# Decoder block on one core: the order of side work in the finishing loop, statistics before the first choice, and one norm weight multiplied on by GpSimd

## The diff under test

Four things are done. In the first stage VectorE takes the statistics of groups 4 to 6 before `choose(0)` instead of after `factors_of_norms(0)`. In the finishing loop the f16 copy (`take`) is split off `gate` and stands one step later on ScalarE, behind the next silu. The steps of the side work are dealt out anew on VectorE, ScalarE and TensorE. And the shared expert's first norm weight (`gain`) moves from one VectorE instruction of 128x2048 to four GpSimd instructions of 128x512.

```diff
 # first stage, VectorE
                 squares_of(0)
+                for g in range(R // 2, R - 1):
+                    statistics(g)
                 choose(0)
                 factors_of_norms(0)
-                for g in range(R // 2, R):
-                    statistics(g)
+                statistics(R - 1)
 # finishing loop, GpSimd
+                def gain(g):
+                    pool.wait_ge(gains_in, 32)
+                    for j in range(G):
+                        pool.wait_ge(s_xl, g * G + j + 1)
+                        pool.tensor_tensor(u[:, j, :], u[:, j, :], gain_up[:, :], ALU.mult).then_inc(s_u, 1)
...
                             low(f, step)
+                        if step == 6 and live(n):
+                            gain(n)
 # VectorE
-                def gain(g):
-                    dve.wait_ge(s_xl, (g + 1) * G)
-                    dve.wait_ge(gains_in, 32)
-                    dve.tensor_tensor(u[:, :, :], u[:, :, :], gain_up[:, :].unsqueeze(1).to_broadcast([P, G, H]),
-                                      ALU.mult).then_inc(s_u, 1)
...
                                 weighted(w, 1)
+                            if step == 2:
                                 scan(w, 1)
-                            if step == 2:
                                 fill(w, 1)
+                            if step == 3:
                                 weighted(w, 2)
                                 scan(w, 2)
-                            if step == 3:
                                 fill(w, 2)
                                 weighted(w, 3)
-                        if live(w):
-                            if step == 3:
+                            if step == 5:
                                 scan(w, 3)
-                            if step == 4:
+                                fill(w, 3)
+                            if step == 6:
                                 quotient(w, 0)
                                 quotient(w, 1)
-                            if step == 5:
-                                fill(w, 3)
-                            if step in (6, 7):
-                                add(w, step - 6)
-                            if step in (7, 8):
-                                quotient(w, step - 5)
-                            if step == 10:
-                                add(w, 2)
-                        if step in (5, 7) and live(s):
-                            shared_out(s, step - 5)
-                            shared_out(s, step - 4)
-                        if live(n):
+                        if step in (4, 7) and live(s):
+                            shared_out(s, 2 * (step // 7))
+                            shared_out(s, 2 * (step // 7) + 1)
+                        if live(w):
+                            if step == 7:
+                                add(w, 0)
+                                quotient(w, 2)
                             if step == 8:
-                                gain(n)
-                            if step == 9:
-                                factors_up(n)
+                                quotient(w, 3)
+                            if step in (9, 10):
+                                add(w, step - 8)
+                        if step == 9 and live(n):
+                            factors_up(n)
 # ScalarE
                     act.activation(silu[:, b, :], bank(2 * b), ACT.Silu,
                                    scale=p.kd[:, 2:3]).then_inc(silu_ready, 1)
+
+                def take(g, j):
+                    b = j % 2
                     act.wait_ge(h_ready, g * KI + j + 1)
...
                             gate(f, step)
+                            if step:
+                                take(f, step - 1)
...
-                            if step == 2:
+                            if step == 3:
                                 inverses(w, (0, 1))
-                            if step == 5:
+                            if step == 7:
                                 inverses(w, (2, 3))
-                        if step == 0 and live(s):
+                        if step == 1 and live(s):
                             quantise_hidden(s)
-                        if step == 3 and live(s):
+                        if step == 2 and live(s):
                             shared_q2T(s)
-                        if step == 6 and live(n):
+                        if step == 5 and live(n):
                             for j in range(G):
                                 shared_normalise(n, j)
+                    if live(f):
+                        take(f, KI - 1)
 # TensorE
-                            if step in (6, 7):
-                                outputs(w, step - 6)
-                            if step >= 9:
+                            if step >= 7:
                                 outputs(w, step - 7)
                         if live(s):
-                            if step == 3:
+                            if step == 2:
                                 shared_q2T(s)
-                            if step in (5, 7):
-                                shared_down(s, step - 5)
+                            if step in (4, 6):
                                 shared_down(s, step - 4)
+                                shared_down(s, step - 3)
```

More of the change, by code:

```diff
@@ L1255, in factors_up @@
                     k = Chain(dve, s_f1, g * F1_STEPS)
-                    dve.wait_ge(s_u, g + 1)
+                    dve.wait_ge(s_u, (g + 1) * G)
                     k(dve.tensor_reduce(sf[:, 0, :], u[:, :, :], AX.X, ALU.max, apply_absolute_value=True))
@@ L1273, in max_hidden @@
                     dve.wait_ge(s_h, (g + 1) * G)
+                    dve.wait_ge(gains_in, 32)
                     dve.tensor_tensor(u[:, :, 0:F], u[:, :, F:2 * F], gain_down[:, :].unsqueeze(1).to_broadcast([P, G, F]),
```

## The computation

```python
# x: 16 x 256 x 512, f32. All 4096 tokens go through three residual steps.
x = x + mixture(layernorm(x))            # 8 experts, top 2 by a softmax, and one shared expert
x = x + wkv(layernorm(x), ctx_2048)      # a scan over time in each channel, then a quotient
x = x + ffn(layernorm(x))                # FP4 weights, silu(gate) * up, y / rms(y); inner size 1408

def _bitlinear(x, w, nw):                # used twice by each expert, the shared one too
    xn = x * rsqrt(mean(x * x) + eps) * nw         # nw: the norm weight
    s = 127.0 / clip(max(abs(xn)), 1e-5)
    return (clip(round(xn * s), -128, 127) / s) @ ternary(w)
```

## Where the time went without the edit

| what | before |
|---|---|
| median time | 1189.09 us |
| range of three runs | 1188.93 to 1189.97 us |
| time of the profiled execution | 1191.85 us |
| its span in the profile | 1190.1 us |
| TensorE matmuls, busy | 938.0 us (79%) |
| VectorE, busy | 795.6 us (67%) |
| ScalarE, busy | 612.3 us (51%) |
| GpSimd, busy | 308.9 us (26%) |

### One profiled run, no edit

One profiled execution on the slowest core, in us unless ns is written; L12 is line 12 of the kernel. 1 busy time (PEld: TensorE's weight loads), 2 busy tenths in 40 slices (PEclk: granted clock), 3 DMA queues, 4 the chain that ended last, 5 costly groups with the idle time before them and its releaser, 6 DMA issues.

```text
span 1190.1 us, 13265 instructions
## 1 busy us (share of the span) xinstructions
PE 938.0 (79%) x4444; PEld 448.8 (38%) x4444; DVE 795.6 (67%) x1463; ACT 612.3 (51%) x1011; POOL 308.9 (26%) x288
## 2 busy tenths in 40 slices
PE   5712655533237899989989998998999899999997
PEld 1211323211113344434534443453444345444443
DVE  5597988867796877677677767767776865852111
ACT  1256898655546555564465556446555624442220
POOL 2007554102202132223213312321331232121120
PEclk9955678756657999999999999999999899999999
DMA  9955553341201011200200020021001001000000
GB/s 333 371 147 168 177 168 117 138 152 54 76 13 36 18 37 55 81 7 1 89 18 1 19 89 1 1 72 35 1 18 46 9 1 54 19 1 28 8 1 36
DMA packets 49331, 80.16 MB, mean 67 GB/s; under 512 B 13877, under 2 KB 15029, under 8 KB 49264
## 3 DMA queue, kind: packets, MB, share of 16 engines
q1 hardware_dynamic: 41456, 66.68, 16.7%
q0 software_dynamic: 7808, 12.64, 3.7%
HBM read 75.06 MB, written 14.71 MB: 75 GB/s over the span
## 4 chain that ended last, share of the span: by engine, by line
PE 31%; DVE 21%; ACT 15%; issue 10%; POOL 1%; DVEq 0%; ACTq 0%; POOLq 0%
PE psum L1625 5%; PE psum L1623 5%; PE psum L1624 5%; PE psum L1607 4%; PE psum L1608 4%; PE psum L1610 4%; DVE hidden L1233 3%; PE psum L1643 2%; ACT L1435 2%; ACT silu L1435 2%; DVE sum_v L1192 2%; DVE shared_u L1250 2%; DVE shared_factors L1257 2%; ACT shared_u L1457 1%; PE psum L1565 1%
## 5 line engine op out<-in xcount | busy, mean ns | idle before, releaser
L1607 PE MATMUL psum<-xh,w_gu_h 128*128 128x512 f16 x704 | 272.3, 387 | 37.2 <-DVE hidden L1233 33.9
L1608 PE MATMUL psum<-xlo,w_gu_h 128*128 128x512 f16 x704 | 271.9, 386 | 0.0
L1132 POOL TENSOR_TENSOR middle<-hidden,middle 128x512 f16<-128x512 f32 x88 | 112.8, 1281 | 392.0 <-ACT middle L1439 392.0
L1610 PE MATMUL psum<-xh,w_gu_l 128*128 128x512 f16 x704 | 183.1, 383 | 0.0
L1233 DVE SCALAR_TENSOR_TENSOR hidden<-psum,kd,silu 128x512 f32<-128x512 f32 x88 | 65.6, 745 | 155.9 <-ACT silu L1435 155.8
L1439 ACT ACTIVATE middle<-hidden 128x512 f16<-128x512 f32 x88 | 55.5, 630 | 187.4 <-DVE hidden L1233 187.4
L1623 PE MATMUL psum<-w_d,middle 128*128 128x512 f16 x352 | 133.4, 379 | 0.0
L1624 PE MATMUL psum<-w_d,middle 128*128 128x512 bf16 x352 | 133.4, 379 | 0.0
L1625 PE MATMUL psum<-w_d,middle 128*128 128x512 f16 x352 | 133.4, 379 | 0.0
L1607 PEld LDWEIGHTS psum<-xh,w_gu_h 128*128 128x128 f16 x704 | 69.8, 99 | 128.9 <-DVE hidden L1233 45.1
L1610 PEld LDWEIGHTS psum<-xh,w_gu_l 128*128 128x128 bf16 x704 | 69.6, 99 | 85.8 <-issue 4.7
(11 more groups left out here) (312 smaller groups left out, 1718.8 us busy)
## 6 DMA issues: line engine op xcount, KB each, us to landing
arena<-in_x SPq DMA_DIRECT2D x8, 1024.0 KB, 9.9
vT<-in_ctx SPq DMA_DIRECT2D x32, 256.0 KB, 3.1
out<-hidden SPq DMA_DIRECT2D x32, 256.0 KB, 2.1
arena<-in_xT SPq DMA_DIRECT2D x6, 1024.0 KB, 10.9
slot_rows<-arena SPq DMA_DIRECT2D x8, 768.0 KB, 4.4
x_ring<-in_x SPq DMA_DIRECT2D x6, 1024.0 KB, 5.7
w_d<-in_Wd SPq DMA_DIRECT2D x6, 512.0 KB, 13.9
w_d<-in_Wg SPq DMA_DIRECT2D x2, 1024.0 KB, 10.5
```

Of the source, the lines that this page charges most:

```text
L1132: pool.tensor_tensor(hl[:, j, :], h[:, j % 2, :], hh[:, j, :], ALU.subtract).then_inc(hl_ready, 1)
L1607: pe.matmul(bank(2 * b + n), p.w_gu_h[:, k, a], xh[:, k, :], start=(k == 0), stop=False)
L1608: pe.matmul(bank(2 * b + n), p.w_gu_h[:, k, a], xlo[:, k, :], start=False, stop=False)
L1610: mm = pe.matmul(bank(2 * b + n), p.w_gu_l[:, k, a], xh[:, k, :], start=False, stop=(k == KH - 1))
```

## Timing with the edit

New time over old: 0.9533, so faster.

The changed kernel takes 1133.78 us (median of four runs, 1133.01 to 1134.6) against 1189.14 us: 55.4 us or 4.7% less, ratio 0.9533 with a 95% interval of 0.9517 to 0.955. The profiled spans are 1131.3 and 1190.1 us.

What follows compares the result with a forecast made beforehand. The prediction took TensorE as the finishing loop's bound, apart from its waits for hidden. Its sum was 1189 - 31 (those waits) - 5 (first stage) = 1153 us, with a range of 1142 to 1168.

Steps and rivals of the forecast that it cites:

- The cause: Finishing loop: ScalarE waited 5.08 us for hidden before its copy, then did inverses, so silu came late and TensorE stood 3.39 us.
- The bound: Finishing loop: TensorE sets the pace, losing 33.9 us of its group's 37.2 us idle to gate_up waiting for hidden.
- 31 of 33.9 us back: Finishing loop: the later copy and inverses and smaller VectorE portions recover 31 of the 33.9 us of waits for hidden.
- The norm weight on GpSimd at no price: Finishing loop: gain's 2.28 us leave VectorE for four GpSimd pieces, about 5.1 us on a mostly idle engine, priced at nothing.
- The prediction's way to a slower kernel: Finishing loop: GpSimd's gain and second inverses delay hidden, waits grow some 1.5 us each, about 1200 us; slower had chance 0.04.
- 5 us from the first stage: First stage: twelve statistics, 7.2 us, move into VectorE's idle time; loads may be late, so 5 us is taken.

## Review

### Why the prediction was too high

The prediction was 1153 us, with a range of 1142 to 1168; the kernel took 1133.8 us.

**The main cause.** In the finishing loop TensorE's work in a full iteration takes 97.23 us, and before the change an iteration took 105.34 us, because `gate_up` had to wait for a chain through ScalarE and VectorE: silu, product, f16 copy, inverses with three table loads, next silu. The table loads of one iteration of the kernel before, the last of them for that silu:

```profile
715.14 1.28 ACT L1418 ACT_TABLE_LOAD   x1
...
717.79 1.28 ACT L1421 ACT_TABLE_LOAD   x1
...
720.44 1.28 ACT L1435 ACT_TABLE_LOAD   x1
```

The change takes that chain out of TensorE's way: its waits for the product fell from 33.9 us to none, the loop from 810.1 to 757.4 us. Of the 58.8 us between the profiled spans the loop has 52.7 and the stages in front of it 6.1.

**No part does it alone.** On the kernel before, the copy one step later took 20.9 us off, and the copy with the inverses one step later 32.0 us (1157.8 us). On the changed kernel, the copy put back cost 18.2 us (1152.0 us), the first inverses put back in front of the silu of step 3 cost 39.0 us (1172.7 us), and the norm weight put back on VectorE cost 3.1 us (1136.9 us). What VectorE's and TensorE's new steps are worth without the rest was not run, but four kernels that all have the copy one step later show that it depends on ScalarE's order. With the first inverses in front of the silu of step 3, a full iteration without matmuls at half clock took 102.04 us with the other engines' old order and 101.83 us with their new one. With the inverses behind that silu it took 100.9 and 97.23 us. The new order of the others (with the norm weight on GpSimd) is thus worth 0.2 us an iteration in the one case and 3.7 in the other. The step of the second inverses differs between these kernels too, and its share was not measured.

**The cause: right. The bound: only after the change.** The prediction saw TensorE waiting for the product, and ScalarE's copy and inverses in front of the late silu. The two edits that put them back show it: with the first inverses put back `gate_up` again waited 29.7 us for the product. With the copy put back 18.2 us were lost, though there `gate_up` waited only 3.8 us for the product and the rest came from ScalarE's being late with other work; on the kernel before, the copy one step later cut that wait from 33.9 to 26.2 us. But the prediction also took TensorE for what sets the pace of the loop before, less the waits in its rows. There the chain through ScalarE and VectorE set it, as the lengths of two iterations further below show.

**31 of 33.9 us back: this step failed.** The prediction put the gain of the loop at 31 of the 33.9 us for which `gate_up` sat idle before the product. The loop gave 52.7 us. The step took the idle time in one group of rows for all that TensorE could win. In an account of TensorE's time three things were missing. First, all of it came back, 33.9 us, and 3.0 us of shorter waits before the shared expert's transposes went with it. Second, at every wait two matmuls lose their overlap. In the timeline of the kernel before:

```profile
706.70 1.03 PE L1610 MATMUL psum<-xh,w_gu_l 128*128 128x512 f16 x4
708.23 0.39 PE L1607 MATMUL psum<-xh,w_gu_h 128*128 128x512 f16 x1 [0.51 <-DVE hidden L1233]
```

Matmuls last 379 ns but start 216 ns apart (twelve in 2.59 us). The four that began at 706.70 would have been followed by the next at 707.56; it began at 708.23, so the wait cost 0.67 us and its row says 0.51. With 35 waits at 0.163 us that is 5.7 us. Third, behind the longest wait of an iteration (2.75 or 3.39 us) TensorE ran at half clock for a while, in five of seven iterations. Here it does so after 3.39 us idle in front of 723.26; the last row is the stretch that follows, with its granted clock of 0.50:

```profile
724.36 0.60 PE L1608 MATMUL psum<-xlo,w_gu_h 128*128 128x512 f16 x1
724.74 0.63 PE L1607 MATMUL psum<-xh,w_gu_h 128*128 128x512 f16 x1
725.17 0.63 PE L1608 MATMUL psum<-xlo,w_gu_h 128*128 128x512 f16 x1
725.60 1.91 PE L1610 MATMUL psum<-xh,w_gu_l 128*128 128x512 f16 x4
```

```profile
724.50:727.70 3.20, 3.20 (x9) 1.06 (x7) 3.13 (x5) 0.86 (x2) 0.60 (x1) 0.50 0.00 0
```

The starts are 0.43 us apart, the lower of the two levels of the granted clock (1.2 against 2.4 GHz). The loop before had 52 such matmuls and the changed one 8: 44 at 0.216 us are 9.5 us. Together 33.9 + 3.0 + 5.7 + 9.5 make 52.1 of the 52.7 us. The Trainium skill, page "TensorE: Matmul & The Clock Gate", section "Wait — 56ns, not 53.3ns?", gives starts 426.7 ns apart at the low clock and 215.7 ns at the high one for 512 columns; the traces agree (0.43 and 0.216 us).

This account does not make the half clock a cause of its own: in the kernel before, an iteration with eight such matmuls and 5.38 us of waits took 105.34 us, and one with none and 6.66 us of waits took 105.17 us. There the chain through the other engines set the length, and slow matmuls only took the place of waiting. So the rows of the kernel before held the better forecast: the length of an iteration against TensorE's work at full clock. For the first of the two that work is 105.34 less 5.38 of idle, less six waits at 0.163, less eight matmuls at 0.216, some 97.2 us; the changed kernel took 97.23.

**The norm weight on GpSimd at no price: nearly right.** The prediction took 1281 ns for each of the four pieces and put the move at nothing. Over the run the pieces took 1270 ns at the median and 1418 ns in the mean; in the shown iteration three took 1.26 to 1.27 us and the last 1.72 us. Putting the norm weight back on VectorE cost 3.1 us, so the move was a small gain. GpSimd and VectorE did hold each other up. In an iteration of the changed kernel, the four pieces and then the last of them:

```profile
611.19 5.41 POOL L1139 TENSOR_TENSOR shared_u<-shared_u,gain_up 128x512 f32<-128x512 f32 x4
...
614.88 1.72 POOL L1139 TENSOR_TENSOR shared_u<-shared_u,gain_up 128x512 f32<-128x512 f32 x1
```

```profile
615.39 1.75 DVE L1217 TENSOR_TENSOR kt<-kt,inverse 128x512 f32<-128x512 f32 x1
...
617.79 0.75 DVE L1242 SCALAR_TENSOR_TENSOR hidden<-psum,kd,silu 128x512 f32<-128x512 f32 x1
...
619.51 0.68 DVE L1217 TENSOR_TENSOR kt<-kt,inverse 128x512 f32<-128x512 f32 x1
```

A product of the same shape took 1.75 us beside GpSimd's last piece and 0.68 us after it. With the norm weight back on VectorE the first of the two took 0.69 us:

```profile
616.79 0.69 DVE L1209 TENSOR_TENSOR kt<-kt,inverse 128x512 f32<-128x512 f32 x1
```

The prediction's way to a slower kernel was that GpSimd and the second inverses hold `hidden` up, to about 1200 us. In this iteration it came to 1.07 us of VectorE's time, and TensorE did not wait for it. The Trainium skill, page "GPSIMD Engine Reference", section "1. Specifications", says that GpSimd shares its way to the on-chip memory with VectorE and gets in the way of VectorE instructions with two inputs from there; these rows agree.

**5 us from the first stage: right.** Twelve of the 16 statistics moved into VectorE's idle time before the choice. The token lists came 6.7 us earlier (84.36 against 91.06 us), with loads partly late as feared, and with this part alone the kernel took 4.1 us less (interval of the ratio 0.995 to 0.9975).

### What to carry to other kernels

Where one engine should set the pace of a loop, compare the length of an iteration with that engine's own work at full speed, start to start; the idle time in its rows leaves out the overlap lost at each wait and the stretch at a lower clock. In the program of an engine, put what others wait for (here the silu) in front of what itself waits (the copy of a product, a pair of functions with table loads), one step apart. Parts of such a reordering can need each other: the inverses behind the silu took 1.1 us off an iteration with the other engines' old order (there the second pair moved a step too) and 4.6 us with their new one. So a part tried alone can look like a quarter of its worth, while the copy was worth about the same alone (20.9 us) and in the whole (18.2 us).

### What was not expected of the hardware

The clock did not fall after every like wait. With the first inverses put back, iterations 0 to 5 each had 4.18 us of waits, the longest 2.4 us; half-clock matmuls came in iterations 0, 1 and 4 (16, 8 and 9 of them; iteration 0 has 8 in the changed kernel too) and in no other. The same order of work thus gave iterations of 101.83 and of 103.52 us.

A change of table on ScalarE cost 1.28 us in the timeline: the load began at 587.56, 0.02 us after the copy of 586.92 (0.62 us) had ended, and the first logarithm began at 588.86. The Trainium skill, page "ScalarE: Activation LUTs", section "What ACT_TABLE_LOAD costs", gives about 2.66 us for a change, 1283 ns of it the load and the rest a drain; here the load agrees and no drain shows, so the measurement decides.
